# Requesting and splitting the base, logit and low-rank weights ahead of the first batch, from ScalarE's queue

**Profile.** One profiled execution on the slowest core, in us unless ns is written; L12 is line 12 of the kernel. 1 busy time (PEld: TensorE's weight loads), 2 busy tenths in 40 slices (PEclk: granted clock), 3 DMA queues, 4 the chain that ended last, 5 costly groups with the idle time before them and its releaser, 6 DMA issues.

```text
span 1237.4 us, 32486 instructions
## 1 busy us (share of the span) xinstructions
PE 1225.3 (99%) x7162; PEld 1056.0 (85%) x7162; DVE 859.6 (69%) x2203; ACT 720.3 (58%) x1953; POOL 675.3 (55%) x741
## 2 busy tenths in 40 slices
PE   8999999999999999999999999999999999999998
PEld 4778888888888888888888888888888888888887
DVE  4656677676677676677676677676676776776665
ACT  3336656666655666655666655666665666555622
POOL 0546566655566655566655566655566655566300
PEclk9999999999999999999999999999999999999999
DMA  8965434344334344333334333334333434334301
GB/s 276 340 189 151 114 89 113 106 112 109 109 92 114 106 111 111 109 92 111 108 110 113 99 101 108 111 106 117 99 101 107 113 106 117 90 109 106 90 23 46
DMA packets 216778, 143.31 MB, mean 116 GB/s; under 512 B 163875, under 2 KB 177324, under 8 KB 216756
## 3 DMA queue, kind: packets, MB, share of 16 engines
q1 hardware_dynamic: 191476, 77.31, 24.7%
q10 hardware_dynamic: 20160, 48.96, 11.2%
q0 software_dynamic: 5120, 16.78, 4.9%
HBM read 134.43 MB, written 8.53 MB: 116 GB/s over the span
## 4 chain that ended last, share of the span: by engine, by line
PE 96%; DVE 1%; ACT 1%; DMA 1%; SPq 0%; POOL 0%; issue 0%; ACTq 0%; POOLq 0%
PE b_o L1178 18%; PE bank L1150 18%; PE b_y L1165 14%; PE b_q L1123 14%; PE bank L1171 12%; PE b_kv L1112 7%; PE b_q L1133 2%; PE b_kv L560 2%; PE b_o L768 1%; PE bank L549 1%; PE bank L740 1%; PE b_y L549 1%; DMA junk<-in_lgT 1%; PE b_o L549 1%; PE b_kv L1130 1%
## 5 line engine op out<-in xcount | busy, mean ns | idle before, releaser
L1304 ACT ACTIVATE P<-P,nb,rstd 128x640 f32<-128x640 f32 x252 | 231.7, 920 | 324.6 <-DVE nb L1432 318.1
L1426 DVE CUSTOM_DVE_ANT_0 P<-bank,mask 128x640 f32<-128x640 f32 x256 | 211.0, 824 | 121.8 <-PE bank L1150 114.4
L1280 ACT ACTIVATE pT_hi<-bank 128x512 fp32r<-128x512 f32 x320 | 179.5, 613 | 58.9 <-PE bank L1171 58.9
L1408 DVE TENSOR_TENSOR pT_lo<-bank,pT_hi 128x512 fp32r<-128x512 f32 x320 | 201.6, 675 | 1.4 <-ACT pT_hi L1280 1.4
L1534 POOL TENSOR_TENSOR oT_lo<-oT,oT_hi 128x512 fp32r<-128x512 f32 x64 | 82.5, 1289 | 196.2 <-ACT oT_hi L1284 196.1
L1171 PEld LDWEIGHTS bank<-ident,P 128*128 128x128 f32 x1280 | 146.4, 140 | 36.3 <-ACT P L1304 18.3
L1171 PE MATMUL bank<-ident,P 128*128 128x128 f32 x1280 | 174.4, 275 | 0.7 <-ACT P L1349 0.7
L1178 PE MATMUL b_o<-pT_hi,v_hi 128*128 128x512 f32 x320 | 138.3, 432 | 1.3 <-DVE pT_lo L1408 1.3
L1123 PE MATMUL b_q<-wg_hi,xT 128*128 (+1 forms) x512 | 138.2, 391 | 0.0
L1178 PE MATMUL b_o<-pT_lo,v_hi 128*128 128x512 f32 x320 | 126.3, 395 | 0.0
L1178 PE MATMUL b_o<-pT_hi,v_lo 128*128 128x512 f32 x320 | 125.6, 393 | 0.0
(11 more groups left out here) (243 smaller groups left out, 2661.2 us busy)
## 6 DMA issues: line engine op xcount, KB each, us to landing
xT<-x1T_dram ACTq DMA_DIRECT2D x62, 512.0 KB, 4.2
wg_raw<-in_wg SPq DMA_DIRECT2D x71, 320.0 KB, 4.1
raw<-in_kT SPq DMA_DIRECT2D x1024, 16.0 KB
bc<-rden_dram SPq DMA_DIRECT2D x64, 256.0 KB, 3.1
mask<-mask_dram ACTq DMA_DIRECT2D x62, 160.0 KB, 4.4
adapter<-in_loraT SPq DMA_DIRECT2D x5, 1024.0 KB, 7.1
x1T_dram<-base_raw ACTq DMA_DIRECT2D x8, 512.0 KB, 4.6
adapter<-in_xT SPq DMA_DIRECT2D x8, 256.0 KB, 9.2
```

The source lines that it names most:

```text
L1280: A.activation(pT_hi[:, k % NPT], bank[(k % 4) // 2][:, 512 * (k % 2):512 * (k % 2) + 512], ACT.Copy).then_inc(s_pth, 1)
L1304: A.activation(P[:, h], P[:, h], ACT.Exp, bias=nb[:, h:h + 1], scale=rstd[:, par, h:h + 1], accum_out=den[:, h:h + 1]).then_inc(s_ex, 1)
L1408: V.tensor_tensor(pT_lo[:, k % NPT], bank[(k % 4) // 2][:, 512 * (k % 2):512 * (k % 2) + 512], pT_hi[:, k % NPT].bitcast(F32), ALU.subtrac ...
L1426: V.tensor_tensor_reduce(out=halves(P[:, h]), in0=bank[h % 2][:, :].rearrange("p (t n) -> p t n", t=2)[:, :, 0:NKEY // 2], in1=halves(mask ...
```

**Old kernel.**

- time, median of 3 runs: 1239.4 us (1238.66 to 1240.73)
- profiled execution, its own time: 1239.64 us
- its span in the profile: 1237.4 us
- granted TensorE clock: 1.0 throughout
- TensorE busy, of the span: 1225.3 us, 99%
- VectorE, ScalarE, GpSimd busy: 859.6, 720.3, 675.3 us
- chain that ended last: TensorE 96%, VectorE 1%, ScalarE 1%, DMA 1%

**Reference program.**

```python
def layer0(x):
    y = einsum('bsi,boi->bso', x, weight[adapter_ids])          # one 512x512 adapter a batch
    w, sel = top_k(y @ gate_w.T, 2); w = softmax(w)             # 8 experts
    result = y @ base_w.T + base_b
    low = einsum('bsd,erd->ebsr', y, lora_A)                    # rank 16 of each expert
    return x + result + 2 * einsum('ebsr,eor,bse->bso', low, lora_B, w_full(w, sel))
# layer 1: attention with a paged cache (32 query heads, 8 key heads), then a gated low-rank product
x = x + layer0(x)
x = x + layer1_ffn(layer1_attention(x))
```

**Change tried.** The loads of base (1,024 KB), lg (272 KB) and lb (256 KB) leave SyncE's queue and become ScalarE's first instructions. ScalarE then rounds base, lg and lb, all before its first copy of y; VectorE subtracts their rests right behind `angles`, and the second angle's reduction (`quarter_on`) moves behind the rest of the first turned y. TensorE waits for the split of base and lg in one place, before the first product with lg. The third adapter's load moves ahead of those of bias and x. Nothing else differs, and the arithmetic is the same.

```diff
--- before.py
+++ after.py
@@ -240,13 +240,10 @@
         sp.dma_start(w_raw[0][:, HK2:KT], t["loraT"][bass.ds(first, 1), D // 2:D].rearrange("o (k p) n -> p (o k) n", p=128)).then_inc(s_w0[1], 16)
         sp.dma_start(ident[:, :], t["ident"]).then_inc(s_ident, 16)
         load_w(1)
-        sp.dma_start(lg_raw, t["lgT"].rearrange("(k p) n -> p k n", p=128)).then_inc(s_low_w, 16)
-        sp.dma_start(base_raw[:, :, :], t["baseT"].rearrange("(k p) n -> p k n", p=128)).then_inc(s_base, 16)
-        sp.dma_start(lb_raw, t["loraBT"]).then_inc(s_lb, 16)
         sp.dma_start(iota8[:, :], rows(t["expert"], E0)).then_inc(s_iota, 16)
+        load_w(2)
         sp.dma_start(bias, rows(t["base_b"], D)).then_inc(s_bias, 16)
         load_x(0, 0)
-        load_w(2)
         load_wg(0, 0)
         sp.dma_start(keyno, t["keyno"].rearrange("(o n) -> o n", o=1).to_broadcast([B, L])).then_inc(s_const, 16)
         sp.dma_start(seq_ci[:, :], t["seq"].rearrange("(b o) -> b o", o=1)).then_inc(s_const, 16)
@@ -430,13 +427,7 @@
                 x1T_parts(n - 2)
             y_parts(n)
             if n == 0:
-
-                for half in range(2):
-                    part = slice(HK2 * half, HK2 * (half + 1))
-                    dve.wait_ge(s_whi, 2 + half)
-                    V.tensor_tensor(base_lo[:, part], base_raw[:, part], base_hi[:, part].bitcast(F32), ALU.subtract).then_inc(s_wlo, 1)
-                dve.wait_ge(s_whi, 4)
-                V.tensor_tensor(lb_lo, lb_raw, lb_hi.bitcast(F32), ALU.subtract).then_inc(s_wlo, 1)
+                quarter_on()
             if n > 0:
                 low_parts(n - 1)
             gates(n, None if n == 0 else 1 - slot, rotate_q if n == B - 1 else None,
@@ -452,9 +443,14 @@
         link(V.tensor_tensor(ang, pos[:, :].unsqueeze(2).to_broadcast([128, B, 64]),
                              invf[:, :].unsqueeze(1).to_broadcast([128, B, 64]), ALU.mult))
         angles()
-        dve.wait_ge(s_whi, 1)
+        for half in range(2):
+            part = slice(HK2 * half, HK2 * (half + 1))
+            dve.wait_ge(s_whi, 1 + half)
+            V.tensor_tensor(base_lo[:, part], base_raw[:, part], base_hi[:, part].bitcast(F32), ALU.subtract).then_inc(s_wlo, 1)
+        dve.wait_ge(s_whi, 3)
         V.tensor_tensor(lg_lo, lg_raw, lg_hi.bitcast(F32), ALU.subtract).then_inc(s_wlo, 1)
-        quarter_on()
+        dve.wait_ge(s_whi, 4)
+        V.tensor_tensor(lb_lo, lb_raw, lb_hi.bitcast(F32), ALU.subtract).then_inc(s_wlo, 1)
         schedule(step)
         x1T_parts(B - 2)
         return (lambda: low_parts(B - 1)), (lambda: finish(B - 1, 1)), (lambda: x1T_parts(B - 1)), (lambda: dve.wait_ge(s_mst, 16))
@@ -503,11 +499,6 @@
             if n == 0:
                 act.wait_ge(s_red, 1)
                 A.activation(trig[0], red[0], ACT.Sin).then_inc(s_trig, 1)
-                act.wait_ge(s_base, 16)
-                A.activation(base_hi[:, 0:HK2], base_raw[:, 0:HK2], ACT.Copy).then_inc(s_whi, 1)
-                A.activation(base_hi[:, HK2:KT], base_raw[:, HK2:KT], ACT.Copy).then_inc(s_whi, 1)
-                act.wait_ge(s_lb, 16)
-                A.activation(lb_hi, lb_raw, ACT.Copy).then_inc(s_whi, 1)
                 act.wait_ge(s_red, 2)
                 A.activation(trig[1], red[1], ACT.Sin).then_inc(s_trig, 1)
             if n > 0:
@@ -528,9 +519,17 @@
             if n == B - 2:
                 cached_hi()
 
-        y_copy(0)
+        act.dma_start(base_raw[:, :, :], t["baseT"].rearrange("(k p) n -> p k n", p=128)).then_inc(s_base, 16)
+        act.dma_start(lg_raw, t["lgT"].rearrange("(k p) n -> p k n", p=128)).then_inc(s_low_w, 16)
+        act.dma_start(lb_raw, t["loraBT"]).then_inc(s_lb, 16)
+        act.wait_ge(s_base, 16)
+        A.activation(base_hi[:, 0:HK2], base_raw[:, 0:HK2], ACT.Copy).then_inc(s_whi, 1)
+        A.activation(base_hi[:, HK2:KT], base_raw[:, HK2:KT], ACT.Copy).then_inc(s_whi, 1)
         act.wait_ge(s_low_w, 16)
         A.activation(lg_hi, lg_raw, ACT.Copy).then_inc(s_whi, 1)
+        act.wait_ge(s_lb, 16)
+        A.activation(lb_hi, lb_raw, ACT.Copy).then_inc(s_whi, 1)
+        y_copy(0)
         schedule(step)
         x1T_hi(B - 2)
 
@@ -540,12 +539,10 @@
     def tensor(pe, project_kv, project_q):
         PE = nc.tensor
 
-        def product(out, pairs, start=True, stop=True, second=None):
+        def product(out, pairs, start=True, stop=True):
 
             terms = [(a[i], w[j]) for i, j in ((0, 0), (0, 1), (1, 0)) for a, w in pairs]
             for m, (a, w) in enumerate(terms):
-                if second is not None and m == len(pairs):
-                    pe.wait_ge(*second)
                 mm = PE.matmul(out, a, w, start=start and m == 0, stop=stop and m == len(terms) - 1)
             return mm
 
@@ -589,18 +586,16 @@
             if n > 0:
                 low_turn(n - 1)
             if n == 0:
-                pe.wait_ge(s_wlo, 1)
+                pe.wait_ge(s_wlo, 3)
             pe.wait_ge(s_ylo, n + 1)
             product(p_lg[:, 0:NLG], [((yT_hi[:, k, :], yT_lo[:, k, :]), (lg_hi[:, k, :], lg_lo[:, k, :]))
                                      for k in range(KT)]).then_inc(s_lg, 1)
-            if n == 0:
-                pe.wait_ge(s_whi, 3)
-            else:
+            if n > 0:
                 if n == 1:
                     pe.wait_ge(s_wlo, 4)
                 low_out(n - 1, 1 - slot)
             product(p_r[slot][:, :], [((yT_hi[:, k, :], yT_lo[:, k, :]), (base_hi[:, k, :], base_lo[:, k, :]))
-                                      for k in range(KT)], stop=False, second=(s_wlo, 3) if n == 0 else None).then_inc(s_base_mm, 1)
+                                      for k in range(KT)], stop=False).then_inc(s_base_mm, 1)
             if n > 0:
                 x1_turn(n - 1)
             if n == B - 2:
```

**Estimate beforehand.** TensorE's chain from step 1 was taken as the bound: second adapter at 17.6 us plus 7.5 us of products starts step 1 at 25.1, +0.3 us, no measurable change. Predicted 1239.5 us, range 1237.4 to 1241.8.

**Outcome.** About level: a run takes 0.32% more time than it did.

| | before | after |
|---|---|---|
| time, median | 1238.3 us (8 runs) | 1242.6 us (8 runs, 1241.0 to 1243.6) |
| ratio | | 1.0032, 95% interval 1.0022 to 1.0041 |
| span of the profiled execution | 1237.4 us | 1241.3 us |
| its own time | 1239.64 us | 1243.52 us |

What follows compares the result with a forecast made beforehand.

Steps and rivals of the forecast that it cites:

- wait for no split of the weights: TensorE before step 1: ScalarE and VectorE should have split all weights by about 15 us; before, the last rest ended at 22.59.
- one adapter product, one lg product and one base product: TensorE from the second adapter's data to step 1: 3.44 + 1.29 + 2.76 = 7.5 us.
- The 2.0 forecast: Most to gain at step 1: 22.8 in place of 24.8 us, if the second adapter's data stayed at 15.29.
- the second adapter's landing as the bound: Start of step 1: second adapter delayed by about 2.3 us, to 17.6, so step 1 starts at 25.1 us, +0.3.
- 1 to 2 us, which its slack hides: First product on TensorE, at 7.66 us before: delayed by 1 to 2 us, hidden by its slack.
- idle room: DMA engines from the first data flow: about 0.75 MB more could have been taken at 340 GB/s.
- the rest: Remaining 0.8 MB of 1.55 MB, at 340 GB/s: delay the second adapter about 2.3 us, the first product 1 to 2.
- a microsecond at step 1 is a microsecond of the total: TensorE's chain after step 0: matmuls run without a gap, so only the start of step 1, 24.77 us, moves the end.
- The strongest way to end slower: Two queues share the DMA engines badly: second adapter lands at 20.5, step 1 at 28, total 1242.6 us; slower overall given 0.12.

**Why the prediction was wrong.**

It forecast no change, 1239.5 us in a range of 1237.4 to 1241.8; the time was 1242.6, slower by 0.32%.

**The main cause.** The change puts 1.59 MB of weights (base, lg and lb, 1,552 KB) ahead of the first adapter in the same 16 DMA engines, and all of them are transferred first. The first matrix product of TensorE starts at 11.04 instead of 7.66 us. TensorE stands for 3.9 us while it waits, its granted clock falls from 1.00 to 0.50, and the product takes 6.49 instead of 3.67 us. With only a quarter of those bytes loaded (zeros stand for the rest, so the output leaves out that part) and all else kept, the product starts at 7.83 us at full clock and the kernel takes 1236.6 us, 6.0 us less than with all of them and 1.8 less than before the change.

**Right: what the change removes.** The prediction said that TensorE would wait for no split of the weights and that step 1 (the first turn of the second batch's y) would start one adapter product, one lg product and one base product, 7.5 us, after the start of the second adapter's product. Measured from start to start in the timeline: 19.85 to 27.39 us, 7.5. Before, it was 15.29 to 24.61, 9.3; the gain is 1.8 us. The 2.0 forecast came from setting the timeline's 15.29 against the chain's 24.77.

**Wrong: which load bounds.** The prediction took the second adapter's landing as the bound, 2.3 us late at 17.6 us, and gave the first product a delay of "1 to 2 us, which its slack hides". That step failed, in its size and in its place. The first product came 3.4 us late, and the slack behind it was 1.5 us (the wait for the second adapter that was there before). The second adapter landed at 16.1 us, 0.8 us later than before, and its product, which started at 19.85, waited for no data at all.

Its estimate of the idle room was about right: up to 5.25 us the DMA engines moved 187 instead of 60 GB/s, 0.67 MB more, where it had counted 0.75. But it charged the rest mainly to the second adapter, and the rest went ahead of the first one: 0.9 MB of the 1.59 (the prediction had 1.55), at 340 GB/s 2.7 us. It also counted as if nothing behind the second adapter had shared the engines with it before. Up to 15.29 us the kernel before had moved 3.7 MB, and the loads up to and with the second adapter are 2.7 MB, so about 1.0 MB requested behind it had gone beside it; that part of the delay it had already.

The other 0.7 us of the first product's delay fall in a stretch with only 91 GB/s, from 7 to 8 us, just before the small rows of seq, tok and invf land, which SyncE requests ahead of the first adapter. With these three loads put behind the first adapter its product started 0.8 us earlier, and the slow stretch moved too, to 138 GB/s from 11 to 12 us. That run also issued the adapter 1.75 us earlier, so how much of this the rows cost is bounded and not priced.

The Trainium skill, DMA: Bandwidth & Descriptors, section Issuing engines are not separate DMA queues, says that DMAs started by different engines run on the same 16 DMA engines and interleave. This case agrees: with the three loads issued from SyncE's queue instead of ScalarE's, still ahead of the first adapter, the first product started at 11.91 us against 11.04 and the kernel took 1243.8 us against 1242.6.

**Missing: the clock.** No term of the sum stood for what happens to TensorE's speed when its first data come late. It is the second largest one: 6.49 - 3.67 = 2.8 us. With zero matmuls filling the wait until 11.6 us the granted clock stayed at 1.00, the product took 3.60 us, step 1 started 2.3 us earlier and the kernel took 1241.2 us, 1.4 less. The Trainium skill, TensorE: Matmul & The Clock Gate, section Part 1: The HAM clock gate, describes a gate that halves the array's clock after the engine has been idle; the windows of the changed kernel agree, 0.50 from 10 to 16 us behind a stretch without a matmul.

**Missing: the store of x1T**, the first batch's turned result of layer 0. The prediction held that a microsecond at step 1 is a microsecond of the total. Behind step 1 another 1.0 us came on top: ScalarE's next rounding waits until the store of the first turned x1 has landed, which took 7.8 us instead of 6.4, and TensorE waits 0.8 us for what follows. In the profiled execution of the run that held the clock it took 8.7 us, and TensorE lost 2.5 us more there than in the changed kernel's profile, part of it to a clock of 0.53. That execution, the slowest of its nine at 1243.4 us, kept nothing of the 2.3 us won at step 1; the seven whose clock stayed at 1.000 took 1239.9 to 1241.6 us. The same store was there before, with ScalarE's wait of 3.2 us for it in the trace, and only just hidden. Why it lands later was not settled. It is not the order of the third adapter's load, nor the issue of the three loads from ScalarE's queue, nor the early issue of the fifth adapter: with each of these undone alone it took 7.5 us. An earlier step 1 does not mend it either: with step 1 at 21.5 us it took 7.8. Nor does a longer queue of loads in front of it explain it: when the store was issued, 2,944 KB requested earlier had not landed in the kernel before and 1,856 KB in the changed one.

The sum, at the products' starts in the timeline: +3.4 (late data) + 2.8 (half clock) - 1.5 (slack) - 1.8 (splits off the path) = 2.9, measured 2.8 at step 1; +1.0 (store) gives 3.8 of the 3.9 us between the spans. The 2.8 rests on the run that held the clock, and the 3.4 and 2.8 together on the run with a quarter of the bytes. That the 1.0 belongs to the change and not to the scatter of traces rests on the profiles of all ten kernels that have the change: from the first turn of x1 to the third they take 19.1 us or more, and 18.4 in the one trace of the kernel before. With a quarter of the bytes, too, step 1 came 3.2 us earlier than before the change, and of these 2.2 were left behind the store.

**Luck.** The strongest way to end slower that the prediction named gives 1242.6 us, the very time measured. Its path is another one: the second adapter landing at 20.5 us and holding step 1 back to 28. The second adapter landed at 16.1 us and nothing waited for it; the late first product, the half clock and the store make up the time. The agreement of the two numbers is luck.

Moving the requests back without moving the bytes out of the way did not help: issued 5 us later, behind the first adapter, the loads left the first product at 7.50 us and full clock, but the second adapter then landed at 19.3 us and the kernel took 1243.5 us; with the first copy of y standing behind the rounding of the last of them as well it took 1245.8 us.

**What to carry to other kernels.**

Idle DMA time at the start of a kernel is only free for bytes that are through before the first needed load is issued. Here 0.9 MB were still under way when it came, and nearly all of them delayed that load and not the one after: count them there. A late first operand cost TensorE twice, 3.4 us in the wait and 2.8 us in the clock at which the product then ran, so each new idle stretch of TensorE in a forecast needs a look at the granted clock behind similar stretches. And on an engine that works in order, a load that is waited for early delays everything behind it, also what did not need it: here the first copy of y, by 7 us.

**What the runs showed of the hardware that was not expected.**

The granted clock in the profile reads 1.00 from the first microsecond, yet the zero matmuls of 512 columns at the start go at two paces. In the run with 37 of them their weight loads start 0.43 us apart up to 5.4 us, and then 26 follow within 5.49 us, 0.21 apart, half of it; the column reads 1.00 for both. At the start of a span it is not to be relied on. Where it fell, at 10 us in the changed kernel, the product's doubled matmul times (1191 ns at most, 592 at full clock) confirm it.

The profiled 14 zero matmuls took from 4.6 to 6.1 us in the nine kernels that have them unchanged, so where the pace doubles differs from execution to execution, and with it the length of the gap behind them.

Small loads were cheap only while nothing was in front: seq, tok and invf, 36 KB together, landed within 2.2 to 2.9 us of their issue in the kernel before and within 6.5 to 6.8 us in the changed one, where VectorE began its angles at 9.63 instead of 5.48 us.
